# One more wait ahead of the second four row sends, in a decoder layer with eight experts

## What was changed

In rounds 2, 3 and 4 GpSimd waits for `C_done` to reach c + 2, which is the second pair of weights of round c, between the first four and the second four sends of batch c - 2. Nothing else differs.

```diff
                     send_rows(c - 2, 0)
                 scatters(first[0:1])
                 if c >= 2:
+                    if c < BARE:
+                        pool.wait_ge(C_done, c + 2)
                     send_rows(c - 2, 1)
                 scatters(first[1:])
                 if c + 2 < NCH:
```

## The program it belongs to

```python
def reference(x, ctx, ...):                          # x, ctx: 4096 tokens of 128
    x = layernorm(x + ssm(x))                        # selective scan, 16 states a channel
    x = layernorm(x + gated_attention(x, ctx, ctx))  # 4 heads, sequences of 64 tokens
    x = layernorm(x + experts(x))                    # the best 2 of 8, weighted
    return x

def experts(x):
    logits = x @ gate_w
    weight, which = top_k(softmax(logits), 2)
    weight = weight / weight.sum(-1, keepdims=True)
    out = 0
    for i in range(8):
        wi = where(which == i, weight, 0).sum(-1)
        h = silu(x @ w1[i]) * (x @ w3[i])            # 128 to 512
        out = out + (h @ w2[i]) * wi[..., None]      # 512 to 128
    return out
```

## The kernel as it stood

| | |
|---|---|
| time, median of 3 | 665.92 us (665.67 to 668.29) |
| profiled execution | 670.71 us, span 669.1 us |
| TensorE matmul, busy | 536.1 us (80%) |
| VectorE, busy | 426.8 us (64%) |
| ScalarE, busy | 321.6 us (48%) |
| GpSimd, busy | 370.4 us (55%) |
| row sends, line 744 | 64, 33.7 + 32.3 us busy |

### Its profile

The page is one execution under the profiler, slowest core; times in us unless marked ns, Lnnn a source line. Parts: engine busy times, 40 slices in busy tenths (PEclk is TensorE's granted clock), DMA queues, the critical chain, the costliest instruction groups (busy, mean ns, idle before and its releaser), DMA issues.

```text
span 669.1 us, 10788 instructions
## 1 busy us (share of the span) xinstructions
PE 536.1 (80%) x3387; PEld 381.7 (57%) x3387; DVE 426.8 (64%) x862; ACT 321.6 (48%) x727; POOL 370.4 (55%) x301
## 2 busy tenths in 40 slices
PE   2588999998999988897674699797996999989600
PEld 0334445353444545786564588686885788989600
DVE  1499989999999992178888555656647222222165
ACT  1464766768677653322232155454643233333327
POOL 1477979898897965212655533626375423323251
PEclk9999999999999999555555589798998899999955
DMA  5334334443444434446353926253637355889394
GB/s 156 127 127 161 127 129 176 155 162 139 175 156 170 174 133 78 109 72 82 74 112 96 260 85 213 89 172 113 198 112 244 120 181 187 298 267 309 131 266 110
DMA packets 83319, 104.51 MB, mean 156 GB/s; under 512 B 40784, under 2 KB 64592, under 8 KB 83136
## 3 DMA queue, kind: packets, MB, share of 16 engines
q1 hardware_dynamic: 74576, 90.99, 44.9%
q0 software_dynamic: 4320, 8.92, 3.9%
q10 hardware_dynamic: 4368, 3.93, 2.0%
HBM read 91.48 MB, written 12.34 MB: 155 GB/s over the span
## 4 chain that ended last, share of the span: by engine, by line
PE 33%; POOL 21%; issue 14%; DVE 13%; DMA 7%; ACT 3%; SPq 1%; POOLq 0%; ACTq 0%; DVEq 0%
POOL hc L646 13%; PE pB L1071 10%; PE pq L1084 5%; PE py L826 4%; PE pa L987 3%; PE py L1071 3%; POOL y_dram L753 2%; DMA dx<-in_ctx_T 2%; ACT x_all L1465 1%; DMA x_all<-y_dram 1%; PE pq L1054 1%; POOL xg_dram L744 1%; DMA y_dram<-dx,xin 1%; POOL bc_rest L602 1%; POOL bcs L610 1%
## 5 line engine op out<-in xcount | busy, mean ns | idle before, releaser
L646 POOL TENSOR_TENSOR hc<-h,Crep 128x1024 f32<-128x1024 f32 x64 | 149.7, 2357 | 14.5 <-DVE h L1515 13.2
L753 POOL DMA_INDIRECT y_dram<-dx,xin x71 | 68.9, 970 | 135.1 <-ACT dx L1386 126.0
L826 PE MATMUL py<-hc,ident 128*128 128x512 f32 x256 | 120.7, 598 | 8.1 <-POOL hc L646 8.1
L1071 PE MATMUL pB<-Crep,wslot 128*128 128x256 f32 (+1 forms) x556 | 114.6, 351 | 9.1 <-DVE Crep L1797 6.8
L1071 PEld LDWEIGHTS pB<-Crep,wslot 128*128 128x128 f32 x556 | 88.2, 200 | 24.9 <-DVE Crep L1797 10.8
L1506 DVE TENSOR_TENSOR u<-dx,pC 128x1024 f32<-128x1024 f32 x64 | 77.2, 1206 | 17.5 <-PE pC L815 17.3
L826 PEld LDWEIGHTS py<-hc,ident 128*128 128x128 f32 x256 | 46.8, 189 | 53.9 <-issue 37.4
L1515 DVE TENSOR_TENSOR_SCAN h<-pB,u 128x1024 f32<-128x1024 f32 x32 | 73.0, 2282 | 1.0 <-ACT pB L1204 0.6
L1515 DVE TENSOR_TENSOR_SCAN h<-pa,u 128x1024 f32<-128x1024 f32 x32 | 73.0, 2281 | 0.0
L1797 DVE TENSOR_TENSOR u<-u,pB 128x512 f32<-128x512 f32 x36 | 24.7, 687 | 75.3 <-PE pB L1071 66.3
L1797 DVE TENSOR_TENSOR Crep<-u,pB 128x512 f32<-128x512 f32 x35 | 24.0, 687 | 65.9 <-PE pB L1071 54.3
(11 more groups left out here) (225 smaller groups left out, 954.0 us busy)
## 6 DMA issues: line engine op xcount, KB each, us to landing
wslot<-in_expert_w SPq DMA_DIRECT2D x46, 768.0 KB, 4.7
Crep<-c_dram SPq DMA_DIRECT2D x64, 512.0 KB, 3.6
h<-m_dram SPq DMA_DIRECT2D x16, 256.0 KB
xin<-xg_dram SPq DMA_DIRECT2D x25, 130.0 KB, 3.9
cT_st<-in_ctx_T SPq DMA_DIRECT2D x8, 256.0 KB, 4.1
dx<-in_ctx_T SPq DMA_DIRECT2D x8, 256.0 KB, 3.1
delta<-in_ctx_tok SPq DMA_DIRECT2D x32, 64.0 KB, 3.6
hc<-y_dram SPq DMA_DIRECT2D x8, 256.0 KB, 8.5
```

What stands on the lines that cost most here:

```text
L646: nc.gpsimd.tensor_tensor(hc[:, K % 4], h[:, K % 3], Crep[:, K % 4].rearrange("p a t -> p (a t)"), ALU.mult).then_inc(hc_done, 1)
L753: nc.gpsimd.indirect_dma_start(out=y2_dram, out_offset=bass.IndirectOffsetOnAxis(ap=xin[:, i % NX, a, D:D + 1].bitcast(i32), axis=0), in_= ...
L826: last = nc.tensor.matmul(py[:], ident[:], hc[:, K % 4, i * CH:(i + 1) * CH], start=False, stop=(K % STEPS == STEPS - 1 and i == 1))
L1071: last = nc.tensor.matmul(bank[:, o * a * P:(o + 1) * a * P], wslot[:, i % NW, stage * F + f * P:stage * F + (f + 1) * P], xgT[i % 2][:, 0 ...
```

## A guess before measuring

In rounds without tiles it saw no engine kept full, waits ending through a short chain of VectorE, TensorE, GpSimd and the load queue. Sum: 665.92 + 7.4 = 673.3 us, range 670.0 to 676.0.

## Measured

Slower: a run takes 1.6% more time than it did.

With the three waits the kernel takes 676.48 us (median of 10 runs, 673.51 to 680.66) against 665.79 us before (median of 10, 664.15 to 669.0): 10.7 us more, a ratio of 1.016 with a 95% interval of 1.013 to 1.0191. The forecast was 673.3 us with a range of 670.0 to 676.0, so the direction was right and the size too small.

What follows compares the result with a forecast made beforehand.

Steps and rivals of the forecast that it cites:

- The step on round 4: Round 4: sends five to eight start 7.3 us later, about 0.1 more for handover; tile loads, context and TensorE slip 7.4 us.
- Nothing in between that has slack: Round 4 to TensorE's next round: send, tile loads, context and TensorE all slip together by 7.4 us, none absorbing any.
- The step on rounds 2 and 3: Rounds 2 and 3: almost no cost; round 2's mask ends near 332.4, its reader starts at 332.64; perhaps a few tenths.
- No contention that later sends would relieve: Rounds 2, 3 and 4: the forecast saw no contention there that moving sends later would relieve; no size given.
- The slip: Behind 374.90: TensorE is at 9 tenths in most slices, so the 7.4 us delay should stay, though part may return.
- The way that the forecast saw to no real change: Delayed transfers meet less traffic, the 7.31 us context load halves, tile rounds absorb the rest: about 667 us; within 0.5%, chance 0.09.
- the main term: Round 4: the 7.4 us slip, the only addition to the 665.92 us of the kernel before.

## Looking back

### Why the prediction was right in direction and too small in size

**What makes the kernel slower.** The main cause, 6.7 of 10.7 us, is round 4: the load queue stands, in its order, at the first tile's rows until the last of eight row sends has landed, and the context for the next round's scores is behind them. TensorE's transpose of those rows and ScalarE's copy of them hold up VectorE's work for the next sends in the same way. The wait moved that last send by 7.65 us. With the wait in round 4 alone the kernel took 674.22 us against 667.54; with nothing but the last send held back, by 3.55 us, it took 670.23 against 667.87. The second cause, some 3.9 us, is that in rounds 2 and 3 the late sends push GpSimd's mask, an operation of 2.35 us for a later batch, beside VectorE's write of xT, the normalized rows of the batch, and one operation there is held until the mask ends. With the wait in those rounds alone the kernel took 671.44 us against 667.54.

**The step on round 4 was right in its mechanism, and its size was close.** The forecast took 7.4 us for the send and let all of it through to TensorE; the time gives 6.7, with an interval of 4.7 to 8.5. With the wait in round 4 alone the send did move by 7.65 us. But it landed faster with a pause ahead of the last four, so that 2.56 us and not 3.81 lay between its start and the first tile's rows, and 6.40 us were left there; the context load was shorter too (6.69 us, not 7.31), and TensorE began round 5 5.79 us late in that trace. "Nothing in between that has slack" was wrong by these amounts.

**The step on rounds 2 and 3 failed.** It said that they should cost almost nothing, a few tenths, since the mask would still end just before its reader, and the sum had no term for them. They cost 3.9 us, which is what the sum lacked. The mask did end in time. But its end was the wrong thing to check: what mattered was what VectorE does while the mask runs. Before, the mask ran from 326.71 to 329.05 us, and the rows of the trace already showed a cast of 128 x 8 values in that stretch at 1.22 us, against 0.14 for the same cast where no mask lies beside it. Moved by some 3.3 us within the round, to 331.00, the mask fell on four operations of 1.11 us in all, which took 3.93. Those are on the chain of their round. The held cast had cost 0.78 us of it, as ScalarE's factor for xT was there in the meantime, so a round loses 2.82 less 0.78, 2.04 us, and the two rounds 4.08. Moving the mask alone, sends untouched, gave xT 3.29 us and the kernel 670.74 us against 667.54. With all three waits and the mask put back ahead of the late sends, xT took its 1.11 us again and the rounds their old length in the trace; the time of that kernel, 675.52 us against 667.54, is too uncertain to show it.

The Trainium skill, in "SBUF — State Buffer", section "Who interferes with whom", names this: VectorE and GpSimd share a pair of ports, a copy, cast or tensor_scalar in a two-port mode and a GpSimd instruction take it from one another, and the one that comes second stands still until the first has ended. The traces agree in kind and in size: the held operations are a cast, a tensor_scalar and a copy, and they ended 0.03 to 0.09 us behind the mask's end. They agree less clearly on the order: the cast began 1.16 us behind the mask's start, but the held operations of xT began 0.10 us (mask moved alone) and 0.72 us (all three waits) ahead of the mask's record, and the copy 0.47.

**"No contention that later sends would relieve" was wrong in a small part, and only half of the question.** What there was, the cast held beside the mask, it did relieve, by 0.78 us a round; it created a larger one.

**The rest.** The slip did stay behind 374.90, as forecast: the issue of the first tile's rows slipped by 10.46 us and the medians by 10.7. The way that the forecast saw to no real change, a context load of half the length, did not happen: it took 6.29 us after and 7.31 before. The direction was no luck, since the main term was the right one; the time missed by 3.2 us because the second term was left out.

### What to carry to other kernels

Delaying work on an engine delays everything behind it in that engine's order, and each piece lands beside something else of its neighbours. For each piece that moves, read from the trace not only who waits for it, but what runs beside its new place, and look for operations that already take many times their usual length beside it: such a row can name a pair that does not overlap, even where the hold costs little yet. When another engine's ordered queue waits on a whole set of transfers, ask first what happens to the last of the set: here holding back that one alone by 3.55 us cost 2.4 us, charged to all that the queue holds behind it.

### What the runs showed of the hardware that was not expected

- The length of the held operation made little difference: beside a mask of 2.35 us a copy of 128 x 4 values took 2.85 us, not 0.17, and a write of 128 x 128 values 3.16, not 0.34. In both cases it is about the GpSimd instruction's length that is paid.
- The held operation starts up to 0.7 us ahead of the mask's own record where a send runs just before the mask (330.28 against 331.00), and 0.10 us ahead where none does. A send beside xT with no mask behind it held nothing. Whether the tail of a send holds VectorE, or the mask's record begins late behind a send, no run here separates. With late sends just ahead of the mask the two rounds lost 3.9 to 4.1 us, without them 2.8.
- TensorE's granted clock rose from half to full (1.2 to 2.4 GHz) at different distances from the start of round 5, and this goes with most of why one pair of profiles differs by 5.0 us where the medians differ by 10.7. In the kernel before, TensorE starts round 5 at 374.90 us; 16 matmuls of L987 take 1.12 us at the lower level and 0.68 at the upper (timeline of TensorE):

```profile
380.40 1.12 PE L987 MATMUL pa<-x1T_all,dx 32*64 32x64 f32 x16
...
391.36 0.68 PE L987 MATMUL pa<-x1T_all,dx 32*64 32x64 f32 x16
```

And the kernel after:

```profile
385.28 1.12 PE L989 MATMUL pa<-x1T_all,dx 32*64 32x64 f32 x16 [5.14 <-DMA dx<-in_ctx_T]
...
390.79 0.70 PE L989 MATMUL pa<-x1T_all,dx 32*64 32x64 f32 x16
```

The granted clock of stretches of 2 us tells it more closely (stretch, us, busy times, PEclk, share and GB/s of the DMA). Before:

```profile
384.90:386.90 2.00, 2.00 (x7) 1.60 (x6) 0.00 (x0) 1.61 (x3) 0.00 (x0) 0.50 0.25 84
386.90:388.90 2.00, 2.00 (x8) 1.63 (x7) 1.43 (x4) 1.70 (x3) 0.00 (x0) 0.64 0.00 0
388.90:390.90 2.00, 2.00 (x17) 1.92 (x16) 0.71 (x3) 1.94 (x4) 0.00 (x0) 1.00 0.00 0
```

And after:

```profile
387.28:389.28 2.00, 2.00 (x6) 1.64 (x6) 0.67 (x1) 1.78 (x2) 1.39 (x3) 0.50 0.71 126
389.28:391.28 2.00, 2.00 (x20) 1.17 (x19) 0.31 (x1) 0.69 (x2) 1.68 (x2) 0.60 0.83 174
391.28:393.28 2.00, 2.00 (x21) 1.78 (x17) 1.76 (x4) 0.27 (x1) 0.96 (x1) 1.00 0.89 271
```

Before, the clock rose between 12 and 14 us into the round, after between 4 and 6 us, and in both TensorE was busy for 2.00 of 2.00 us in every stretch since the round began. From the start of round 5 to the end the first took 294.2 us and the second 288.8, 5.4 us less; an estimate from the rows is that 8 us at half clock cost 4 of them. The other five traces fit: with only the last send of round 4 held back the clock rose 12 to 14 us into the round and 293.2 us followed, in the other four it rose 4 to 8 us into it and 289.0 to 290.8 followed. That one profile rose late and another early does not show in the medians, which differ by 10.7 us. What decides when the clock rises stays open.
